# Rounding the hidden activations of an expert-choice layer in two halves instead of all at once

**Trace summary.** How to read it: one execution, slowest core, us unless ns; L and a number is a source line. 1 busy time by engine, 2 the same in 40 slices (tenths; PEclk the granted TensorE clock), 3 DMA queues, 4 the chain that set the end, 5 groups by cost and what they waited for, 6 DMA issues and landing times. The chain is left out here.

```text
span 570.7 us, 10067 instructions; the slowest of 8 cores (563.5 to 570.7 us)
## 1 busy us (share of the span) xinstructions
PE 466.3 (82%) x3413; PEld 396.4 (69%) x3413; DVE 344.0 (60%) x1144; ACT 246.9 (43%) x487; POOL 188.5 (33%) x200
## 2 busy tenths in 40 slices
PE   4199877799984899788998919799999796899890
PEld 3188865577753699674798917788787585589890
DVE  3768747677836736645446556776786346544643
ACT  2169614566662247523333304365555432433340
POOL 4879206010006135023446638011010113043661
PEclk9999979899996679966999968899999997689996
DMA  7512213434100000038112531432310000011114
GB/s 161 163 57 75 65 27 105 100 111 128 41 2 1 0 1 1 1 81 251 29 29 57 109 90 43 144 103 66 94 38 2 2 1 17 21 28 29 43 39 124
DMA packets 40361, 35.32 MB, mean 62 GB/s; under 512 B 5586, under 2 KB 36645, under 8 KB 40312
## 3 DMA queue, kind: packets, MB, share of 16 engines
q1 hardware_dynamic: 29304, 22.89, 15.5%
q10 hardware_dynamic: 8960, 7.60, 4.5%
q0 software_dynamic: 2048, 4.20, 2.6%
HBM read 23.67 MB, written 10.49 MB: 60 GB/s over the span
## 5 line engine op out<-in xcount | busy, mean ns | idle before, releaser
L918 DVE CUSTOM_DVE_ANT_0 ec_sums<-ec_ps_s,k_within 128x256 f32<-128x256 f32 x128 | 48.4, 421 | 20.3 <-PE ec_ps_s L1093 19.5
L1292 ACT ACTIVATE ec_pT<-ec_ps_t 128x512 f32<-128x512 f32 x64 | 38.2, 598 | 37.0 <-PE ec_ps_t L1115 34.6
L912 DVE TENSOR_REDUCE b_mx<-b_ps_s 128x2 f32<-128x512 f32 x64 | 42.2, 686 | 17.0 <-PE b_ps_s L1093 16.9
L1292 ACT ACTIVATE b_pT<-b_ps_t 128x512 f32<-128x512 f32 x64 | 36.7, 597 | 24.6 <-PE b_ps_t L1106 22.8
L1106 PE MATMUL b_ps_t<-b_qm,b_kz 128*128 128x256 f32 x128 | 36.6, 325 | 6.4 <-DMA b_kz<-k_stack 3.3
L1106 PE MATMUL ec_ps_t<-ec_qm,ec_kz 128*128 128x256 f32 x128 | 37.8, 326 | 1.3 <-DVE ec_qm L926 1.1
L1106 PEld LDWEIGHTS b_ps_t<-b_qm,b_kz 128*128 128x128 f32 x128 | 23.8, 193 | 15.5 <-ACT b_pT L1292 7.1
L1093 PE MATMUL ec_ps_s<-ec_kz,ec_qs 128*128 128x256 f32 x128 | 32.8, 291 | 2.1 <-issue 1.8
L1093 PE MATMUL b_ps_s<-b_kz,b_qs 128*128 128x256 f32 x128 | 32.2, 290 | 2.0 <-issue 1.7
L1106 PEld LDWEIGHTS ec_ps_t<-ec_qm,ec_kz 128*128 128x128 f32 x128 | 24.2, 195 | 9.3 <-ACT ec_pT L1292 5.5
L1039 POOL TENSOR_TENSOR k_x<-k_x,b_on 128x128 f32<-128x128 f32 x8 | 3.6, 455 | 72.9 <-DVE b_on L943 72.9
(11 more groups left out here) (637 smaller groups left out, 1377.4 us busy)
## 6 DMA issues: line engine op xcount, KB each, us to landing
k_rawstack<-in_L_ffn_w SPq DMA_DIRECT2D x12, 256.0 KB, 3.7
k_routed<-in_L_ffn_routed_up SPq DMA_DIRECT2D x8, 256.0 KB, 6.1
k_routed<-in_L_ffn_routed_down SPq DMA_DIRECT2D x8, 256.0 KB, 7.3
b_qs<-q_stack ACTq DMA_DIRECT2D x6, 256.0 KB, 3.8
b_kz<-k_stack SPq DMA_DIRECT2D x24, 64.0 KB, 2.2
ec_qs<-q_stack ACTq DMA_DIRECT2D x6, 256.0 KB, 2.9
ec_kz<-k_stack SPq DMA_DIRECT2D x24, 64.0 KB, 2.0
k_va<-in_c_sel SPq DMA_DIRECT2D x2, 512.0 KB, 7.4
```

Source lines behind the costliest of these rows:

```text
L912: ins = dve.tensor_reduce(mx[:, u, :], ps_s[:, head % 3, :, :], AX.X, ALU.max)
L918: ins = dve.tensor_tensor_reduce(sums[:, head % 2, c, :], ps_s[:, head % 3, c, :], dist["within"][:, c, :], 1.0, LOWEST, ALU.add, ALU.max, ...
L1292: act.activation(pT[:, head % (QUADS * HG), :, :], ps_t[:, head % 2, :, :], ACT.Exp, scale=SM_SCALE).then_inc(sem["probs"], 1)
```

**Starting point.**

| What | Value |
|---|---|
| Time, median of 3 runs | 574.58 us (574.22 to 575.62) |
| Time of the profiled execution | 572.97 us |
| Its span on the slowest core (2) | 570.7 us, cores 563.5 to 570.7 us |
| TensorE busy | 466.3 us (82%) |
| VectorE busy | 344.0 us (60%) |
| ScalarE busy | 246.9 us (43%) |
| Mean granted TensorE clock, core 2 | 0.904 of full speed |
| Expert loop, layer "a" | about 35 to 77 us |
| Expert loop, layer "c" | about 201 to 246 us |

**Reference program.**

```python
def _L0_ffn_ref(x, router_w, w1, b1, w2, b2):      # x is layer-normed, 32 x 256 x 128
    capacity = max(1, int(Sz * CAP_FACTOR / E) + 1)                 # 65
    scores = softmax(einsum('bsd,ed->bse', x, router_w), axis=-1)
    gate_vals, sel_idx = top_k(swapaxes(scores, 1, 2), capacity)
    tokens = x[b_idx, sel_idx]
    h = einsum('becd,edh->bech', tokens, w1) + b1[None, :, None, :] # 128 -> 512
    h = gelu(h, approximate=False)
    y = einsum('bech,ehd->becd', h, w2) + b2[None, :, None, :]      # 512 -> 128
    return zeros_like(x).at[b_idx, sel_idx].add(y * gate_vals[..., None])

x = x + 0.5 * _L0_ffn_ref(_layernorm(x), ...)      # tag "a" in the profile
x = x + _L0_attn_ref(_layernorm(x), ...)           # tag "b"
x = x + 0.5 * _L0_ffn_ref(_layernorm(x), ...)      # tag "c"
x = x + 0.5 * _L1_ffn_ref(...)                     # "d"; then attention "ec", "em"; then "f"
```

**Modification.** Rounding (ACT) and rest (DVE) are made in two halves of two chunks (520 elements per partition instead of 1040). ScalarE's order becomes Gelu of half 0, rounding of half 0, Gelu of half 1, rounding of half 1, with waits for the buffers of two experts ago by halves. VectorE makes the rest of half 0, then stores the last expert's outputs, then makes the rest of half 1. `down(e)` waits for each half ahead of its first matmul on it. VectorE's share of the spread matrices moves behind the rests, and for groups 1 to 3 one step earlier.

```diff
-            def rest_of_h(e):
-                if e >= 2:
+            def rest_of_h(e, half):
+                if e >= 2 and half == 0:
                     dve.wait_ge(s_y, e - 1)
-                dve.wait_ge(s_hh, e + 1)
-                dve.tensor_tensor(hl[:, e % 2, :, :], h[:, e % 2, :, :], hh[:, e % 2, :, :].bitcast(F32), ALU.subtract).then_inc(s_hl, 1)
+                dve.wait_ge(s_hh, 2 * e + half + 1)
+                cs = slice(2 * half, 2 * half + 2)
+                dve.tensor_tensor(hl[:, e % 2, cs, :], h[:, e % 2, cs, :], hh[:, e % 2, cs, :].bitcast(F32), ALU.subtract).then_inc(s_hl, 1)
...
-                if odd and p < SLOT_GROUPS:
-                    spread_tokens(dve, p, range(BATCH // 2), s_spread[0])
+                if step < E:
+                    rest_of_h(step, 0)
                 if 1 <= step <= E:
                     store_y(step - 1)
                 if step < E:
-                    rest_of_h(step)
+                    rest_of_h(step, 1)
                 if step == 0:
                     store_slots()
+                if step == 1:
+                    spread_tokens(dve, 0, range(BATCH // 2), s_spread[0])
+                if not odd and 1 <= p < SLOT_GROUPS:
+                    spread_tokens(dve, p, range(BATCH // 2), s_spread[0])
...
             def down(e):
-                pe.wait_ge(s_hh, e + 1)
-                pe.wait_ge(s_hl, e + 1)
                 if e:
                     pe.wait_ge(s_yT, e)
                 for c in range(FC):
+                    if c % 2 == 0:
+                        pe.wait_ge(s_hh, 2 * e + c // 2 + 1)
+                        pe.wait_ge(s_hl, 2 * e + c // 2 + 1)
                     ins = three(pe, ps_y[:, 0:NW], weights(e), (slice(None), 1, slice(c * D, (c + 1) * D)),
                                 (hh[:, e % 2, c, :], hl[:, e % 2, c, :]), c == 0, c == FC - 1)
...
             def gelu(e):
-                if e >= 2:
-                    act.wait_ge(s_hl, e - 1)
                 for half in range(2):
+                    if e >= 2:
+                        act.wait_ge(s_hl, 2 * (e - 2) + half + 1)
                     act.wait_ge(s_up[half], e + 1)
+                    cs = slice(2 * half, 2 * half + 2)
                     for c in range(2 * half, 2 * half + 2):
                         ins = act.activation(h[:, e % 2, c, :], ps_h[:, c, 0:NW], ACT.Gelu, bias=W["b1"][:, e, c:c + 1])
                     ins.then_inc(s_gelu[half], 1)
-                if e >= 2:
-                    act.wait_ge(s_y, e - 1)
-                for half in range(2):
+                    if e >= 2 and half == 0:
+                        act.wait_ge(s_y, e - 1)
                     act.wait_ge(s_gelu[half], e + 1)
-                act.activation(hh[:, e % 2, :, :], h[:, e % 2, :, :], ACT.Copy).then_inc(s_hh, 1)
+                    act.activation(hh[:, e % 2, cs, :], h[:, e % 2, cs, :], ACT.Copy).then_inc(s_hh, 1)
```

**Effect.** Change in run time: -1.3%.

The changed kernel takes 0.9868 of the time of before, 95% interval 0.9834 to 0.9902: faster by 1.3%, or 7.6 us, which from 574.58 us makes 567.0 us. The profiled execution took 566.17 us against 572.97 us. (The times of both kernels hold executions some per cent longer, in which one die runs at a lower clock; the ratio leaves them out.)

A forecast was written before the change was run, and what follows sets the result against it. The prediction took TensorE as nearly always busy where the change acts, the chain showing only where uncovered. Gains of 1.4 + 1.2 + 0.4 = 3.0 us gave 571.6 us, range 568.8 to 574.6 us.

The forecast's parts named there:

- The last expert: Last expert of both layers: TensorE's waits of 2.08 us ("c") and 1.8 us ("a") shrink by 1.4 and 1.2 us.
- The steps between: Layer "c", last expert: last rounding ends near 236.1, rest of half 1 near 236.8, second-half down products start near 236.95.
- The middle of layer "c": Layer "c" before the last expert: Gelu, rounding, rest and down products covered by next expert's up products; no gain counted.
- The middle of layer "a": Layer "a", two waits ahead of down products, VectorE late while also splitting weights: 0.4 of 1.2 us given back.
- The clock: Stretches at half clock shift, named only within the slower case of 577 us; no gain from it in the sum.
- The danger that did not come: Layer "a": Gelus of half 1 delayed by a rounding, up products wait 0.6 us in several steps; 577 us, slower 0.07.
- The costs of halving: ScalarE and VectorE: about 0.1 us extra on each for each expert, staying under TensorE's work.

**Why the prediction was right in direction and too small in size.**

The forecast was 571.6 us with a range of 568.8 to 574.6 us, a gain of 3.0 us. The kernel takes about 567.0 us (ratio 0.9868, interval 0.9834 to 0.9902), a gain of 7.6 us. The direction was right, and so was the mechanism at the last expert. The time lies below the whole range, as the sum left out most of the gain: it took the work of ScalarE and VectorE on the hidden activations to be hidden everywhere else in layer "c", and it was not.

**Main cause.** The hidden activations' rest (VectorE) leaves the in-order queue in two pieces, one of them ahead of the store of the last outputs, and the down products start on the first piece. In layer "c" that removes the waits ahead of down products at every second expert and shortens the one at the last; in layer "a" it shortens them, and two smaller waits grow. Two stretches show it: the middle, from the first up product of expert 2 to the first down product of expert 6, and the end, from there to the end of the last down products. Over both, layer "c" went from 26.14 to 22.77 us and layer "a", with its end taken at full clock, from about 27.16 to 25.00 us: 5.5 us together, means over eight cores. With the halves alone, and the spread matrices left in place, middle and end of layer "c" were 19.00 and 4.09 us (20.87 and 5.27 before, 18.93 and 3.84 changed). With the spread moved alone they were 20.95 and 4.97 us. With the halves and the moved spread, but down products that wait for both pieces, they were 19.56 and 4.56 us.

**The last expert: right.** The prediction gave back 1.4 us in layer "c" and 1.2 us in layer "a" at the last expert, where TensorE waited 2.08 and 1.8 us. Measured: the end went from 5.27 to 3.84 us, or 1.43 us, and from 4.96 to 3.85 us at full clock, or 1.11 us. The steps between came out as forecast too: down products on the second half were to start 1.75 us behind the last product of expert 6 in layer "c", and started 1.68 us behind it. The products on the first half start as soon as VectorE has stored the outputs of expert 6, which is now what they wait for.

**The middle of layer "c": the step that failed.** The prediction said that the chain of Gelu, rounding and rest is covered everywhere but at the last expert, and set nothing for the middle of "c". It fell by 1.94 us. In each of the three steps that have no transpose between up and down products TensorE stood still for about 0.5 us. The waits were in the trace of the kernel before; its list showed them as three waits for "issue" of 1.0 us in total, and they were passed over as small. Start-to-start distances show their size: 0.61 us from the last up product to the first down product, where 0.12 us is the pace. All three are about 0 in the changed kernel. That makes 1.54 us (0.57, 0.49 and 0.49 us in the mean over the cores). A shorter wait between the first transpose and its down products gives 0.15 us, and 0.24 us are shorter starts: in these three steps the 12 down products took 1.52 us behind a wait, and 1.44 us without one.

**The middle of layer "a": mis-sized.** The prediction gave back 0.4 of 1.2 us of waits, read as two from the list; the stretch fell from 22.20 to 21.15 us, by 1.05 us. By the distance between starts TensorE lost 2.9 us in this stretch, in five places, and 1.8 us in three in the changed kernel (means over the cores). The waits ahead of down products fell from 2.4 us in four places to 0.58 us in one, that at which the largest, of 1.05 us, stood before; it now hangs on VectorE's store of the last outputs. But the wait ahead of the first scatter grew from 0.44 to 0.89 us, and a new one of 0.37 us stands ahead of the first transpose; both are for VectorE, which also splits weights here.

**The clock: left out of the sum, its part not settled.** The prediction named shifting half-clock stretches only as a danger. In the profiles they were shorter: TensorE was granted half clock for 93.9 us of a core's span in the mean, against 102.0 us before (93.2 us with useless matmuls put into the last wait of the unchanged order, 103.4 us with the spread matrices moved alone). The tails of the layers (from the scatter of the left-over slots to the last output transpose) and the end of "a" fell by 0.85 + 0.66 + 0.48 us, and the stretch between the two in "a" by 0.29 us: 2.3 us in the mean. The starts of the loops, up to expert 2, moved by +0.96 us in "a" and -0.57 us in "c", so 1.9 us net. With useless matmuls put into the last wait of the unchanged order, the two tails fell by 1.46 and 0.71 us, though the wait itself stayed. So the clock's part seems to hang on how busy TensorE is around that wait, as far as one profile of each kernel with eight cores can show. The Trainium skill, "TensorE: Matmul & The Clock Gate", Part 1, says that the throttled state is the default and that activity releases it; the trace agrees, as 10 of 16 tails ran at full clock with the filling and 2 of 16 without it. Against a firm share for the changed kernel stands that only 5 of its 16 tails ran at full clock, and that the tail of "a" was just as short, 4.49 us, with the spread matrices moved alone and the wait as long as before.

**The danger that did not come.** The prediction's other side was that Gelu of half 1, now behind a rounding, would hold up the next up products in layer "a". The middle of "a" became shorter, and none of its up products starts more than 0.28 us behind the matmul before it. The costs of halving stayed hidden, as forecast, though each was above the forecast 0.1 us: a rest of 1.23 us became two of about 0.70 us, a rounding of 1.07 us two of 0.64 us, each of which overlaps its neighbours a little, and VectorE and ScalarE are busy 2.7 and 2.5 us longer in the whole kernel, under TensorE's work. The Trainium skill, "VectorE: DVE Perf Modes", section "The TRN2 errata — SBUF-src ops pay a fixed extra latency per instruction", says that on VectorE and ScalarE a fixed cost falls on each instruction that reads from SBUF; the trace agrees, with about 0.16 us more for each operation split in two.

**What stays open.** The waits (5.5 us) and the clock (about 1.9 us net) make 7.4 of the 8.9 us by which the mean span of the two profiles fell; the others are spread over the start, the layers behind and the stretches between, and were not traced. The time of the slowest core does not separate the parts, as the intervals of the experiments' ratios are wider than the effects. The mean span of the eight cores, averaged over the executions that the ratios use, does so for the halves:

| Kernel | Executions | Mean span, us | Standard error, us |
|---|---|---|---|
| kernel before | 11 | 567.6 | 0.5 |
| spread matrices moved alone | 4 | 566.0 | 0.4 |
| useless matmuls in the last wait | 6 | 566.1 | 0.8 |
| all of the change, but down products wait for both halves | 6 | 562.1 | 0.8 |
| halves alone | 3 | 560.5 | 0.9 |

The halves alone are worth 7.2 us by it. The 1.5 us of the useless matmuls, on which the clock's part rests, is less than two standard errors of the difference (0.9 us), so that part is not shown by the spans. The spans of the kernel with the spread moved alone fell by 1.6 us, though its middles and ends gained only 0.3 to 0.4 us; the rest of that is not explained either.

**What to carry to other kernels.**

When one engine's in-order queue serves two consumers, splitting the longer operation lets one piece go ahead of the shorter one, so that less of it is left behind. Here 1.31 of the 1.94 us gained in the middle of layer "c" were there although the down products still waited for both pieces, and their earlier start on the first piece gave the other 0.63 us. Look for waits by the distance between starts of matmuls against their usual pace: three waits of 0.33 to 0.36 us in the list were 0.49 to 0.52 us each. Small waits that come back in every second step can weigh more than the one large wait at the end.

**What the runs showed of the hardware.**

The same tail of a layer, with the same instructions, took 3.4 us on some cores and 5.6 us on others of the same execution, at a granted clock of 1.00 and 0.52. With 1.8 us of useless matmuls put in nearly 6 us ahead of it, 10 of 16 tails ran at full clock, against 2 and 3 of 16 in the two kernels with these waits left empty (2.1 to 2.4 us between starts). The first down product behind a wait took 0.20 us to the start of the next, against 0.12 us in the flow, so that each wait taken away in the middle of layer "c" also returned 0.08 us; behind a transpose the first down product took 0.20 us without any wait.
